# A one-core transformer block with a matrix exponential: vector work, an identity subtraction and two branches moved to other slots

## The chip, the cores and the metric

One NeuronCore of a Trainium2 chip runs the whole kernel. The metric is the device time of one launch in microseconds. All data is fp32.

## What is computed

```python
# x: (16, 128, 144), cond: (16, 144); C = 144, 16 heads of 9, FF = 576, RD = 64
ada = silu(c) @ W_ada + b_ada                      # six shifts, scales and gates per batch
h = layernorm(x) * (1 + scale_msa) + shift_msa
x = x + gate_msa * attention(h)                    # 16 heads, softmax over 128 positions
h = layernorm(x) * (1 + scale_mlp) + shift_mlp
x = x + gate_mlp * (gelu(h @ W_fc1 + b_fc1) @ W_fc2 + b_fc2)
U = qr(P).Q                                        # (144, 64)
A = skew(silu(cond) @ W.T + b)                     # 64 x 64 per batch
R = expm(A)
z = x @ U
out = x + (z @ R - z) @ U.T
```

## The kernel before

**The blocks.** TensorE (PE), VectorE (DVE), ScalarE (ACT) and GpSimd (POOL) each run a program of their own, written out by hand and tied together by semaphores. Each engine takes its instructions in the order in which they are written. The middle of the kernel is `attention(b)` for b = 0 to 17: in block b the scores of batch b, the softmax and the values of batch b-1 and the closing work (projection, gate, residual sum) of batch b-2 run side by side. A block has four quarters q = 0 to 3. The functions named below that take a number work for the batch of that number.

**The elimination.** The factor U is found by a Gauss elimination in 63 steps, numbers 0 to 62. Steps 0 to 2 stand ahead of the blocks, and the others sit one to a quarter (dictionary `STEPS`, which leaves out the last quarter of each fifth block). For step k, PE broadcasts rows of Z (`step_rows`, L1438 and L1442); then DVE does nine short operations (`eliminations`, L893 to L914); PE's next `step_rows` waits for the last of them, L914. PE thus hands a step to DVE in a quarter, and in the next quarter waits until it comes back, unless the work between has lasted longer.

**The matrix exponential.** In blocks 0 and 1 `generator_stage` on PE makes the entries of A (`generator_entries`, four matmuls of 504 columns in fp32, L1185 and L1186). ACT copies them out, and 63 DMAs put them in their places in A0. In block 7 PE makes the first power and two small products, which DVE reads with `any_over(0)` and `any_over(1)` (L831 to L835): the table `mod2r` and `flag`, which says whether more squarings are asked for. PE's `bank4_read(7)` waits for both before `inputs_T(9)` (L1314) writes the same PSUM bank 4. In blocks 12 to 15 the matrix is squared four times, and Xm then holds R.

**The moments.** `moments(n)` (L686 and L689) computes mean and variance of four batches of x for the first layer norm. It runs for n = 1, 2, 3 in blocks 0, 1, 2.

**The end of the blocks.** In block 17 PE and DVE each load `flag` into a register and branch (`more_squarings`); for this input the loop behind it isn't taken. `normalized_again(j)` on DVE (L871 and L873, two operations) prepares batch j for the MLP. PE turns it with `transposed_again(j)` (L1323 and L1324), and ACT (`modulated_main`, L516) and DVE (`modulated_rest`, L880) apply shift and scale; `transposed_again(j)` waits for both of batch j-1. The closing work of the last batch is `divided(15)` (L931, L932, writes ON), `normalized_T(15)` (L1408), two ACT copies to oT (L582, L583), `projection` (L1413), `gated(15)` (L920, writes tmp), the residual sum on POOL (L428), `statistics` and `variances` (L924, L939).

**Behind the blocks.** `products` on PE (L1564) multiplies Xm by UT in 16 matmuls. It waits for `s_R` from DVE and for `modulated_main` and `modulated_rest` of batches 0 to 3. DVE brings the result to M_all (L1071), and the MLP of 16 batches in four groups follows (`fc1_last` L1574 and L1577, `fc1_main` L1583, `fc1_rest` L1589, `fc2` L1599), and then the rotation.

Of the kernel before, what the change touches and what calls it, by code (L numbers as in the profile page):

```python
# [6 lines left out]
ALU = mybir.AluOpType  # L7
# [58 lines left out]
def adaln_block_then_rotation(nc, x, cond, W_qkv, b_qkv, W_proj, b_proj, W_fc1, b_fc1, W_fc2, b_fc2,  # L66
                              W_ada, b_ada, P, W, bvec, gates_dram, out):
    B, L, C = x.shape
# [3 lines left out]
    RD = P.shape[1]  # L72
# [6 lines left out]
    NC = B // 2  # L79
# [13 lines left out]
    with ExitStack() as ctx:  # L93
# [7 lines left out]
        bank = [banks[:, i, :] for i in range(8)]  # L101
# [18 lines left out]
        eye2 = sb("eye2", [128, RD])  # L120
# [44 lines left out]
        M_all = sb("M_all", [128, B // 2, C])  # L165
# [468 lines left out]
        def _(dve):  # L634
# [91 lines left out]
            def generator(part):  # L726
# [7 lines left out]
                if part == 2:  # L734
                    nc.vector.tensor_reduce(rowsq[:, :], A0[:, :, :], AX.X, ALU.add).then_inc(s_rsq, 1)

            def scaled(part):

# [97 lines left out]

            def more_squarings():
                dve.wait_ge(s_flag, 1)
                dve.wait_ge(s_Y, 1 + SQ)
                dve.wait_ge(s_X, 1 + SQ)  # L840
                asked = dve.value_load(flag[0:1, 0:1])
                with dve.If(asked > 0):
                    with dve.Fori(0, XSQ) as i:
# [15 lines left out]
                        dve.sem_inc(s_xs, 1)  # L859
                dve.sem_inc(s_R, 1)  # L860

# [109 lines left out]
            def attention(b):  # L971
                for q in range(4):
# [4 lines left out]
                    if q == 2 and b == MATRIX + 1:  # L977
                        scaled(0)
                    if q == 2 and b == POWER:
                        any_over(0)  # L980
                        any_over(1)
                    if q == 2 and b == HALVES:
# [20 lines left out]
                    if q == 3 and b == B + 1:  # L1003
                        more_squarings()
                        statistics(B - 1)
                    if q == 0 and b == B:
                        transposed_E()
                    if q % 2 == 1 and b in (B - 2, B - 1):
                        normalized_again(2 * (b - B + 2) + q // 2)
                    if q == 1 and b == B:  # L1010
                        scaled_UT()
                    if q == 3 and b == B:
                        U_copied()
                        dve.wait_ge(s_mod2r, 2)
                    if q == 3 and b in (7, 11, 15):
                        variances(b - 7, b - 3)
# [9 lines left out]
                    if q == 3 and b == HALVES:  # L1026
                        halves_joined(1)
                    if q == 0 and 0 <= b < 3:
                        moments(b + 1)
# [14 lines left out]
                    if q == 0 and b == POWER:  # L1044
                        scaled(2)
                    if q == 3 and b == 1:
                        dve.wait_ge(s_gld, 16)
# [12 lines left out]
            generator_weights(1)  # L1060
            generator_weights(2)
            generator_weights(3)
            eliminations(2)
            for b in range(0, B + 2):
                attention(b)

            def products_evacuated():

                dve.wait_ge(s_Mp, 1)
                for n in range(4):  # L1070
                    TT(M_all[:, 2 * n:2 * n + 2, :], bank[n][:, 0:2 * C].rearrange("p (s c) -> p s c", s=2),  # L1071
                       UT[:, :].rearrange("p (a c) -> p a c", a=1).to_broadcast([128, 2, C]), ALU.subtract).then_inc(s_M, 1)

# [51 lines left out]
        def _(pe):  # L1125
# [351 lines left out]
            def attention(b):  # L1477
# [21 lines left out]
                if weighing(b):  # L1499
                    values(b - 1, 0)  # L1500
                if not 0 <= b < ENTRIES:
                    generator_stage(b)
                if b == B:
                    U_parts(b, 1)
                step(b, 2)
                if 0 <= b < ENTRIES:
                    generator_stage(b)
                if closing(b):
                    bank5_read(b)
                    normalized_T(b - 2)  # L1510
                if b == B + 1:
                    transposed_again(2)
                if weighing(b):
                    scores_T(b - 1, 1)
                step(b, 3, projection if closing(b) else None)
                if b == B + 1:
                    more_squarings()
                    transposed_again(3)
# [180 lines left out]
```

## Time and profile before

| | us |
|---|---|
| three runs of the kernel | 306.15, 309.29, 315.15 |
| their median | 309.29 |
| the profiled execution, its own time | 306.15 |
| its span, first to last instruction | 304.4 |
| PE busy in it | 270.9 |
| DVE busy in it | 211.4 |
| ACT busy, POOL busy | 130.3, 105.1 |

The profiled execution is the fastest of the three. The span is 1.75 us shorter than its time. PE's mean granted clock in it was 0.982 of full speed. Busy times are sums over an engine; they overlap between engines.

### The profile page before, as it was taken

The page shows a single profiled execution, that of the slowest core. Times are in us where ns is not written, and L with a number is a line of the kernel's source. Part 1 is how long each engine was busy: PE and PEld are TensorE (multiplying, and loading weights), DVE is VectorE, ACT ScalarE, POOL GpSimd, SP SyncE. Part 2 cuts the span into 40 slices and gives each one's busy share as a digit, 9 for nine tenths or more (in the row PEclk, how much of TensorE's full clock was granted, in tenths as well). Part 3 has the DMA queues.
Part 4 walks back from the last instruction along what each step waited for, and adds up shares of the span by engine and source line. Part 5 has one row for each costly group of instructions (what it writes and reads, how often), then busy time and mean ns, then how long its engine had stood idle before and what let it go on. Part 6 is the DMA issues. An engine that isn't in the chain of part 4 may idle for free.

```text
span 304.4 us, 8835 instructions
## 1 busy us (share of the span) xinstructions
PE 270.9 (89%) x3215; PEld 196.3 (64%) x3215; DVE 211.4 (69%) x947; ACT 130.3 (43%) x274; POOL 105.1 (35%) x298
## 2 busy tenths in 40 slices
PE   1897999988999989989997898999888699999994
PEld 1666555666767767677775677777665434775983
DVE  6128876997787988899976776766784466732553
ACT  2114254545545544555544455554543245341221
POOL 7412242543432432455423234322334387300000
PEclk9999799999999999999999999999997989999999
DMA  7938000000000000000000000000000000000013
GB/s 212 252 69 278 37 8 7 11 10 8 3 2 2 3 0 2 2 4 3 2 2 3 0 2 2 3 2 3 2 3 0 2 2 0 4 0 0 2 41 116
DMA packets 9779, 8.44 MB, mean 28 GB/s; under 512 B 2064, under 2 KB 9334, under 8 KB 9608
## 3 DMA queue, kind: packets, MB, share of 16 engines
q1 hardware_dynamic: 9380, 7.11, 8.4%
q10 hardware_dynamic: 356, 0.75, 0.8%
q8 instruction: 27, 0.44, 0.6%
q14 instruction: 16, 0.13, 0.1%
HBM read 6.40 MB, written 1.20 MB: 25 GB/s over the span
## 4 chain that ended last, share of the span: by engine, by line
PE 73%; DVE 17%; issue 5%; ACT 2%; POOL 1%; ACTq 1%; DVEq 0%
PE banks L1438 6%; PE banks L1599 5%; PE banks L1328 5%; PE banks L1364 5%; PE banks L1333 5%; PE banks L1583 4%; PE banks L1329 4%; PE banks L1376 4%; PE banks L1196 4%; PE banks L1442 4%; PE banks L1392 4%; DVE qstk L967 2%; PE banks L1413 2%; PE banks L1402 2%; DVE cB L912 2%
## 5 line engine op out<-in xcount | busy, mean ns | idle before, releaser
L412 POOL TENSOR_TENSOR root<-rec,mhalf 128x1 f32<-128x1 f32 x63 | 34.5, 548 | 133.9 <-DVE Z L908 133.9
L967 DVE TENSOR_REDUCE qstk<-banks 128x8 f32<-128x1024 f32 x32 | 39.0, 1220 | 3.2 <-PE banks L1364 3.0
L551 ACT ACTIVATE E<-banks 128x1024 f32<-128x1024 f32 x32 | 32.8, 1025 | 6.5 <-PE banks L1376 6.1
L1438 PE MATMUL banks<-Z,ident 128*128 128x65 f32 x126 | 25.6, 286 | 7.5 <-DVE Z L914 7.0
L893 DVE RECIPROCAL rec<-banks 128x1 f32<-128x1 f32 x63 | 10.2, 162 | 31.5 <-PE banks L1442 28.2
L1438 PEld LDWEIGHTS banks<-Z,ident 128*128 128x128 f32 x126 | 19.5, 192 | 15.9 <-issue 10.5
L1376 PEld LDWEIGHTS banks<-QM,KT 32*128 32x128 f32 x512 | 17.4, 186 | 14.6 <-issue 14.6
L1376 PE MATMUL banks<-QM,KT 32*128 32x128 f32 x512 | 23.5, 298 | 1.2 <-issue 1.2
L1364 PE MATMUL banks<-KT,QT 32*128 32x128 f32 x512 | 23.2, 295 | 1.0 <-DVE wskT L714 0.9
L1442 PE MATMUL banks<-Z,ident 128*128 128x64 f32 (+62 forms) x126 | 22.9, 262 | 0.4 <-DVE Z L914 0.4
L1392 PE MATMUL banks<-E,V 128*32 128x128 f32 x512 | 21.1, 283 | 1.4 <-DVE tmp L920 0.7
L1364 PEld LDWEIGHTS banks<-KT,QT 32*128 32x128 f32 x512 | 17.3, 185 | 7.1 <-issue 7.1
L1442 PEld LDWEIGHTS banks<-Z,ident 128*128 128x128 f32 x126 | 19.2, 192 | 0.6 <-issue 0.6
L1333 PE MATMUL banks<-ident,qstk 128*128 128x128 f32 x128 | 19.2, 273 | 0.0
L1599 PE MATMUL banks<-wfc2a,gT 128*128 128x144 f32 x128 | 18.6, 288 | 0.0
L1599 PEld LDWEIGHTS banks<-wfc2a,gT 128*128 128x128 f32 x128 | 16.7, 190 | 2.3 <-issue 2.3
L908 DVE SCALAR_TENSOR_TENSOR Z<-banks,cG,Z 128x64 f32<-128x64 f32 x63 | 17.6, 279 | 0.0
L914 DVE SCALAR_TENSOR_TENSOR Z<-banks,cB,Z 128x63 f32<-128x63 f32 (+62 forms) x63 | 15.8, 251 | 2.2
L509 ACT ACTIVATE hT<-banks,mod 128x128 f32<-128x128 f32 (+1 forms) x32 | 12.5, 444 | 11.3 <-PE banks L1315 11.3
L1328 PE MATMUL banks<-wqkv,hT 128*128 128x432 f32 x32 | 16.9, 611 | 0.0
L1583 PE MATMUL banks<-hT1q,wfc1a 128*128 128x512 f32 x32 | 16.7, 620 | 0.0
L901 DVE TENSOR_SCALAR cG<-Z,rec,negmask 128x1 f32<-128x1 f32 x63 | 16.7, 265 | 0.0
(248 smaller groups left out, 606.2 us busy)
## 6 DMA issues: line engine op xcount, KB each, us to landing
gates<-gates_dram SPq DMA_DIRECT2D x1, 2304.0 KB, 9.9
x_all<-in_x_dram SPq DMA_DIRECT2D x4, 288.0 KB, 6.3
out_dram<-x_all SPq DMA_DIRECT2D x8, 144.0 KB, 2.0
wskew<-in_L_cond_W_dram SPq DMA_DIRECT2D x4, 283.5 KB
A<-v SPq DMA_DIRECT2D x63, 4.0 KB
wada<-in_L_cond_W_ada_dram ACTq DMA_DIRECT2D x1, 432.0 KB
wfc1a<-in_L_cond_W_fc_dram SPq DMA_DIRECT2D x1, 288.0 KB
wfc2a<-in_L_cond_W_fc_dram SPq DMA_DIRECT2D x1, 288.0 KB
```

The costliest lines, as they stand in the source:

```text
L412: link(nc.gpsimd.tensor_tensor(root[:, at], rec[:, at], mhalf[:, 0:1], ALU.pow))
L551: nc.scalar.activation(E[:, g, :, :, :].rearrange("p r j t -> p r (j t)"), scored(g), ACT.Exp).then_inc(s_E, 1)
L967: nc.vector.tensor_reduce(qstk[b % 2][:, 8 * g:8 * g + 8, D:D + 1].rearrange("p (j r) a -> p r (j a)", r=4), scored(g).rearrange("p r (j m ...
L1328: mm(bank[4][:, 0:3 * C], hT1[:, :], wqkv1[:, :], start=True, stop=False)
L1333: ins = pe.transpose(dst[:, 128 * j:128 * j + 128], stack[:, 4 * j:4 * j + 4, :].rearrange("p h s -> p (h s)"), ident[:, :])
L1364: ins = mm(bank[r][:, 128 * j:128 * j + 128], QT[rows, 2 * g + j, :], KT[b % 3][rows, 2 * g + j, :], start=True, stop=True)
L1376: ins = mm(bank[r][:, 128 * j:128 * j + 128], KT[b % 3][rows, 2 * g + j, :], QM[rows, 2 * g + j, :], start=True, stop=True)
L1392: ins = mm(bank[6][own, cols], weights[:, first:first + 32], E[:, g, 2 * (i % 2) + p, i // 2, :], start=(p == 0), stop=(p == 1))
L1438: mm(bank[7][:, cols], ident[:, k:k + 1].to_broadcast([128, 128]), Z[:, cols], start=True, stop=True).then_inc(s_Grow, 1)
L1442: mm(bank[7][:, cols], ident[:, k - 1:k].to_broadcast([128, 128]), Z[:, cols], start=True, stop=True).then_inc(s_Brow, 1)
L1583: mm(bank[k][:, :], wfc1a[:, 128 * k:128 * k + 128], hT1q[Q % 2][:, :], start=True, stop=False)
L1599: mm(dst, gT[Q % 2][:, k, cols], wfc2a[:, k, :], start=(k == 0), stop=False)
```

## The change

It moves work on DVE and PE to other places in their orders and changes one piece of arithmetic.

- DVE, ahead of the blocks: step 2 of the elimination stands ahead of the last copy of `generator_weights`.
- PE, blocks 0 and 1: `generator_stage(b)` stands ahead of `step(b, 2)`, and not behind it.
- DVE, blocks 0 to 2: `moments(b + 1)` goes from the end of quarter 0 to the end of quarter 1, behind that quarter's step and ahead of the maximum of the scores.
- DVE, block 7: `any_over(0)` goes from the head of quarter 2 to its end, `any_over(1)` to the end of quarter 3.
- DVE, blocks 14 to 16: the four `normalized_again` that were spread over the odd quarters of blocks 14 and 15 stand together at the end of block 16.
- PE and DVE, block 17: the load of `flag` and the branch stand ahead of `transposed_again(2)` and `projection` on PE, and ahead of `modulated_rest(2)` and `gated(15)` on DVE.
- DVE: the branch is followed by a subtraction of the identity from Xm (128x512), so that `products` gives (R - I) times U at once, and the four operations that made M_all as product minus UT become plain copies.

```diff
@@ VectorE
-            def more_squarings():
+            def more_squarings_then_R():
...
-                dve.sem_inc(s_R, 1)
+                TT(Xm[:, :, :], Xm[:, :, :], eye_c, ALU.subtract).then_inc(s_R, 1)
...
-                    if q == 2 and b == POWER:
-                        any_over(0)
-                        any_over(1)
...
-                        more_squarings()
                         statistics(B - 1)
...
-                    if q % 2 == 1 and b in (B - 2, B - 1):
-                        normalized_again(2 * (b - B + 2) + q // 2)
...
                         dve.wait_ge(s_mod2r, 2)
+                        for j in range(4):
+                            normalized_again(j)
+                    if q == 2 and b == B + 1:
+                        more_squarings_then_R()
...
-                    if q == 0 and 0 <= b < 3:
+                    if q == 1 and 0 <= b < 3:
                         moments(b + 1)
...
+                    if q >= 2 and b == POWER:
+                        any_over(q - 2)
...
-                    TT(M_all[:, 2 * n:2 * n + 2, :], bank[n][:, 0:2 * C].rearrange("p (s c) -> p s c", s=2),
-                       UT[:, :].rearrange("p (a c) -> p a c", a=1).to_broadcast([128, 2, C]), ALU.subtract).then_inc(s_M, 1)
+                    nc.vector.tensor_copy(M_all[:, 2 * n:2 * n + 2, :].rearrange("p s c -> p (s c)"),
+                                          bank[n][:, 0:2 * C]).then_inc(s_M, 1)
@@ TensorE
-                if not 0 <= b < ENTRIES:
-                    generator_stage(b)
+                generator_stage(b)
...
                 step(b, 2)
-                if 0 <= b < ENTRIES:
-                    generator_stage(b)
...
                 if b == B + 1:
+                    more_squarings()
                     transposed_again(2)
...
                 if b == B + 1:
-                    more_squarings()
                     transposed_again(3)
```

The first place is TensorE in block 0, from the second half of the scores (writes `banks` from KT and QT) to the end of the block. The rows that read wskT are `generator_entries`, and those that read Z are `step_rows` of steps 5 and 6. Before:

```order
L1364 MATMUL banks<-KT,QT 128x128 x8
L1438 MATMUL banks<-Z,ident 128x65
L1442 MATMUL banks<-Z,ident 128x60
L1185 MATMUL banks<-wskT,sP 16x504
L1186 MATMUL banks<-wskT,sP 16x504
L1185 MATMUL banks<-wskT,sP 16x504
L1186 MATMUL banks<-wskT,sP 16x504
L1438 MATMUL banks<-Z,ident 128x65
L1442 MATMUL banks<-Z,ident 128x59
L1333 MATMUL banks<-ident,qstk 128x128 x4
```

With the change, whose line numbers are two higher here:

```order
L1366 MATMUL banks<-KT,QT 128x128 x8
L1187 MATMUL banks<-wskT,sP 16x504
L1188 MATMUL banks<-wskT,sP 16x504
L1187 MATMUL banks<-wskT,sP 16x504
L1188 MATMUL banks<-wskT,sP 16x504
L1440 MATMUL banks<-Z,ident 128x65
L1444 MATMUL banks<-Z,ident 128x60
L1440 MATMUL banks<-Z,ident 128x65
L1444 MATMUL banks<-Z,ident 128x59
L1335 MATMUL banks<-ident,qstk 128x128 x4
```

The four matmuls stood between the rows of two steps; now the two steps' rows stand next to each other.

The second place is VectorE in block 7, the end of quarter 3: the last row of the step in that quarter, the gate (tmp), the variances (mv), and the maximum of the next block's scores (qstk). Before:

```order
L912 SCALAR_TENSOR_TENSOR cB<-c,w,cG 128x1
L914 SCALAR_TENSOR_TENSOR Z<-banks,cB,Z 128x31
L920 TENSOR_TENSOR tmp<-banks,gates 128x144
L939 BN_AGGR mv<-stats 128x2 x4
L967 TENSOR_REDUCE qstk<-banks 128x4x2
```

With the change:

```order
L914 SCALAR_TENSOR_TENSOR cB<-c,w,cG 128x1
L916 SCALAR_TENSOR_TENSOR Z<-banks,cB,Z 128x31
L922 TENSOR_TENSOR tmp<-banks,gates 128x144
L941 BN_AGGR mv<-stats 128x2 x4
L836 TENSOR_REDUCE nsc<-banks 32x1
L837 CAST flag<-nsc 1x1
L969 TENSOR_REDUCE qstk<-banks 128x4x2
```

The two operations that write `flag` came here from the head of quarter 2, a step and a half earlier.

The third place is VectorE at the end of block 16 and in block 17, from the copies of U to ON. Before:

```order
L960 COPY U<-banks 128x64
L962 TENSOR_SCALAR U2m<-banks,group 128x64 x4
L924 BN_STATS stats<-x_all 128x6
L880 TENSOR_SCALAR hT2q<-banks,mod2r 128x128
L931 RECIPROCAL rsum<-banks 128x16
L932 TENSOR_TENSOR ON<-banks,rsum 128x144
```

With the change:

```order
L964 TENSOR_SCALAR U2m<-banks,group 128x64 x4
L873 TENSOR_SCALAR xnq<-x_all,mv,rstd 128x128
L875 TENSOR_SCALAR xrq<-x_all,mv,rstd 128x4x16
L873 TENSOR_SCALAR xnq<-x_all,mv,rstd 128x128
L875 TENSOR_SCALAR xrq<-x_all,mv,rstd 128x4x16
L873 TENSOR_SCALAR xnq<-x_all,mv,rstd 128x128
L875 TENSOR_SCALAR xrq<-x_all,mv,rstd 128x4x16
L873 TENSOR_SCALAR xnq<-x_all,mv,rstd 128x128
L875 TENSOR_SCALAR xrq<-x_all,mv,rstd 128x4x16
L926 BN_STATS stats<-x_all 128x6
L882 TENSOR_SCALAR hT2q<-banks,mod2r 128x128
L933 RECIPROCAL rsum<-banks 128x16
```

Eight operations, the four `normalized_again`, now stand ahead of `statistics(14)`, `modulated_rest(0)` and `divided(15)`.

## Rows read from the trace of the kernel before

**Rows 1.** The page: PE clock granted in 40 slices, and shares of the last chain

```profile
PEclk9999799999999999999999999999997989999999
...
PE 73%; DVE 17%; issue 5%; ACT 2%; POOL 1%; ACTq 1%; DVEq 0%
```

**Rows 2.** Timeline, block 0: start us, us, engine, instruction, idle before and releaser

```profile
35.29 0.43 PE L1438 MATMUL banks<-Z,ident 128*128 128x65 f32 x2
...
35.87 1.02 PE L1185 MATMUL banks<-wskT,sP 128*16 128x504 f32 x2
...
39.35 0.43 PE L1438 MATMUL banks<-Z,ident 128*128 128x65 f32 x2
...
40.04 0.17 DVE L893 RECIPROCAL rec<-banks 128x1 f32<-128x1 f32 x1 [1.68 <-PE banks L1442]
...
41.74 0.41 PE L1438 MATMUL banks<-Z,ident 128*128 128x65 f32 x2 [0.41 <-DVE Z L914]
```

**Rows 3.** Timeline of PE, block 1, the rows of two steps

```profile
47.16 0.44 PE L1438 MATMUL banks<-Z,ident 128*128 128x65 f32 x2
...
51.88 0.43 PE L1438 MATMUL banks<-Z,ident 128*128 128x65 f32 x2
```

**Rows 4.** Timeline of DVE, block 2, moments(3), a step and a maximum

```profile
57.07 0.93 DVE L686 BATCH_NORM_STATS2 stats<-x_all 128x6 f32<-128x144 f32 x4
58.04 0.38 DVE L689 BATCH_NORM_AGGREGATE mv<-stats 128x2 f32<-128x6 f32 x4
58.55 0.17 DVE L893 RECIPROCAL rec<-banks 128x1 f32<-128x1 f32 x1
...
60.52 1.21 DVE L967 TENSOR_REDUCE qstk<-banks 128x8 f32<-128x1024 f32 x1
```

**Rows 5.** Timeline, block 7 and the head of block 8

```profile
120.50 0.14 DVE L835 CAST flag<-nsc 1x1 int32<-1x1 f32 x1
...
124.48 0.27 PE L1314 MATMUL banks<-ident,xn 128*128 128x128 f32 x1
...
125.61 1.20 DVE L967 TENSOR_REDUCE qstk<-banks 128x8 f32<-128x1024 f32 x1
```

**Rows 6.** Timeline, end of block 15: normalized_again(3), the sum on POOL, the variances

```profile
227.03 0.34 DVE L871 TENSOR_SCALAR xnq<-x_all,mv,rstd 128x128 f32<-128x128 f32 x1
227.20 0.52 POOL L428 TENSOR_TENSOR x_all<-x_all,tmp 128x144 f32<-128x144 f32 x1 [1.74 <-DVE tmp L920]
...
227.69 0.37 DVE L939 BATCH_NORM_AGGREGATE mv<-stats 128x2 f32<-128x6 f32 x4
```

**Rows 7.** Timeline: normalized_again(0) in block 14, then block 17 and products

```profile
210.02 0.34 DVE L871 TENSOR_SCALAR xnq<-x_all,mv,rstd 128x128 f32<-128x128 f32 x1
...
210.50 1.22 DVE L967 TENSOR_REDUCE qstk<-banks 128x8 f32<-128x1024 f32 x1
...
235.88 0.41 DVE L880 TENSOR_SCALAR hT2q<-banks,mod2r 128x128 f32<-128x128 f32 x1 [0.33 <-PE banks L1324]
...
236.91 0.31 DVE L932 TENSOR_TENSOR ON<-banks,rsum 128x144 f32<-128x144 f32 x1
...
239.08 0.31 DVE L920 TENSOR_TENSOR tmp<-banks,gates 128x144 f32<-128x144 f32 x1 [0.54 <-PE banks L1414]
...
241.39 1.48 PE L1564 MATMUL banks<-UT,Xm 64*64 64x144 f32 x32 [1.53 <-DVE hT2q L880]
...
242.91 1.55 DVE L1071 TENSOR_TENSOR M_all<-banks,UT 128x288 f32<-128x288 f32 x4 [1.80 <-PE banks L1564]
...
244.70 1.56 PE L1583 MATMUL banks<-hT1q,wfc1a 128*128 128x512 f32 x2
```

**Rows 8.** One tile's and one line's instructions: count, ns min/median/max, first and last start

```profile
L1452 PEldq TENSOR_LOAD <-flag x1: 487/487/487, 238.5 to 238.5; - x1
...
L723 DVE TENSOR_TENSOR A<-A,upper x1: 682/682/682, 87.0 to 87.0; 128x512 f32<-128x512 f32 x1
```

**Rows 9.** A stretch: length, busy PE, PEld, DVE, ACT, POOL, granted clock, DMA share, GB/s

```profile
30.00:34.00 4.00, 4.00 (x14) 2.62 (x14) 3.68 (x22) 0.67 (x3) 0.88 (x3) 0.57 0.24 99
```

More of the change, by code:

```diff
@@ L735, in generator @@
                     nc.vector.tensor_reduce(rowsq[:, :], A0[:, :, :], AX.X, ALU.add).then_inc(s_rsq, 1)
+            eye_c = eye2[:, :].rearrange("p (a n) -> p a n", a=1).to_broadcast([128, NC, RD])
             def scaled(part):
@@ L840, in more_squarings @@
                 dve.wait_ge(s_X, 1 + SQ)
-                asked = dve.value_load(flag[0:1, 0:1])
-                with dve.If(asked > 0):
+                more_squarings = dve.value_load(flag[0:1, 0:1])
+                with dve.If(more_squarings > 0):
                     with dve.Fori(0, XSQ) as i:
@@ L1061, in _ @@
             generator_weights(2)
+            eliminations(2)
             generator_weights(3)
-            eliminations(2)
             for b in range(0, B + 2):
```

## The prediction

> **What bounds the kernel now.** I read the page first. In the chain that ended last PE has 73% and DVE 17% [rows 1]: PE is the bound, with an elimination step of DVE in the way where PE has nothing else to do. So the question for each move is not how busy an engine is, but what PE has between the rows of one step and the rows of the next. The timeline of block 0 gives the length of a step [rows 2]. PE begins a step's rows at 39.35, DVE begins its nine operations at 40.04 (0.69 later), and PE begins the next rows at 41.74 (1.70 later). A step and its return thus take 2.3 to 2.4 us; I take 2.35. Other PE work between two steps hides as much of that as it lasts. The third view is the granted clock: three stretches of the page stand below full speed [rows 1], the first at 0.57 for 4 us [rows 9].
>
> **Blocks 0 and 1, the generator.** PE begins step 5's rows at 35.29, the four generator matmuls at 35.87 and step 6's rows at 39.35 [rows 2]. So the generator lasts about 3.5 us and hides step 5 completely: DVE then sat idle for 1.68 us until PE's rows came [rows 2]. With the change the generator takes the place of step 5's rows, 35.3 to 38.8. Then come step 5's rows, and step 6's rows have nothing in front of them but that step: 38.8 + 2.35 = 41.15 against 39.35, **+1.8 us**. What PE does behind it is as before. In block 1 the first half of `scores_T` also stands between the two steps. Before, step 9's rows begin at 47.16 and step 10's at 51.88 [rows 3], 4.72 apart. After, step 9 begins 3.5 later than 47.16 and step 10 another 2.35 later, at 53.0, and `scores_T` fits in the wait: **+1.1 us**. Step 2 of the elimination and the last weight copy only change places in front of block 0. The first scores wait for the copy, the first step's rows for the step, and PE needs both; I take nothing, with 0.6 to either side, a fraction of a step.
>
> **Blocks 0 to 2, the moments.** One `moments` lasts from 57.07 to 58.42, 1.35 us [rows 4]. In block 2 it stands ahead of a step for whose rows DVE would wait anyway: the step begins at 58.55, 0.13 after it. Behind that step DVE has no idle time up to the maximum at 60.52 [rows 4], nor at the next step. Moved there, `moments(3)` pushes maximum and next step by its full length and leaves a hole where it was: **+1.3 us**. In blocks 0 and 1 the move costs nothing while the generator stands in front of the next step: PE's rows come later than DVE is done. That cover goes if the generator turned out shorter.
>
> **Block 7, any_over.** The two operations that write `flag` ended at 120.64 [rows 5], almost 4 us before PE came to `inputs_T(9)` at 124.48, which waits for them. After the move they stand behind the quarter's step, gate and variances, where DVE now starts the next maximum, at 125.61 [rows 5]. Two operations, the last of 0.14 with its predecessor linked to it, end at about 125.95; with 0.14 to cross to PE, `inputs_T(9)` begins at 126.1. That is 1.6 later, and the scores of block 8 and their maximum stand behind it on PE and DVE; a tenth less, since the transposes no longer queue behind others: **+1.5 us**. Queued behind PE's wait are also the next step's rows, so no other path gets around it.
>
> **Block 15, the variances.** `normalized_again(3)` stood from 227.03 to 227.69 ahead of the variances [rows 6], on which POOL and then the scales of U wait. They come up to 0.66 earlier, but POOL's sum of x holds POOL until 227.72 [rows 6], so POOL begins only 0.4 earlier: **-0.4 us**. The other three `normalized_again` hid in idle time of DVE and give nothing, at most 0.5 each.
>
> **Blocks 16 and 17.** A pair takes 0.48 us alone (210.02 to 210.50) [rows 7], and 0.66 while POOL works [rows 6]. POOL has little to do at the end of block 16, so I take 4 x 0.48 = 1.9, and 2.6 as the upper end. DVE was idle for 0.33 ahead of `modulated_rest(0)` [rows 7], which so comes 1.5 later. From there to ON it took 1.03 [rows 7], of which PE's answer is a part; some 0.65 is DVE's own, by an operation of 0.41 and a short one (an estimate). ON comes 1.1 later, and with the 0.4 from block 15, 0.7 later than before. Then PE: its load of `flag` takes 0.487 [rows 8], up to 0.95 with the branch, and it waits for oT. It now stands with `transposed_again(2)` between ON's way to oT and `projection`. Before, the transpose ran while ACT copied, and the load stood behind `projection`. That adds 0.95 for the load and 0.35 for the transposes, 1.3 in all (0.85 if the branch is free). So tmp comes at 239.08 + 2.0. From tmp to `products` (239.08 to 241.39) [rows 7] the way through POOL's sum, statistics, variances and `modulated_rest(3)` stays: **+2.0 us, the 0.4 counted**. The new subtraction costs 0.68, by a DVE operation of two 128x512 inputs [rows 8]. It runs while PE loads its own flag and turns batch 2, and costs 0.68 at most where that cover is gone. The copies into M_all replace four operations that end at 244.46, while `products` and `fc1_last` keep PE until 244.70 [rows 7]. Had they cost nothing, `fc1_main` would not start earlier; were they twice as long, PE would wait some 0.2 for the first and DVE would be 1.5 late.
>
> On the price of the pairs the trace shows 0.48 without POOL and 0.66 beside it [rows 6, 7]. The Trainium skill, page "SBUF — State Buffer", section "SBUF: two separate sides", says why: DVE's two-port operations and POOL share one port pair, and one of them blocks for a whole instruction. By that rule 1.9 becomes 2.6 only where POOL is at work, and the sum 0.7 more.
>
> **The sum.** 1.8 + 1.1 + 1.3 + 1.5 + 2.0 = 7.7 us. On the profiled execution's own 306.15 (span 304.4) that is 313.9, or 2.5% slower. Its time is 3.1 below the median of the three runs, which would give 317.0. I take the middle, **315.5 us**.
>
> **Rivals.**
>
> *More time at the lower clock.* The change opens gaps on PE: 1.7 us in block 0, 1.1 in block 1, 1.4 in block 7, and more in block 17. The stretch at 0.57 shows the price [rows 9]: 4 us there do what 2.3 us do at full speed, so each new one costs up to 1.7. 0.57 is a mean in which most of the stretch ran at 1.2 GHz. For it: the low stretches on the page stand at the start and in blocks 16 and 17, where PE waits most. Against it: waits of 0.4 in each block left the clock alone. One or two more stretches give 7.7 + 1 to 3 us, so 317 to 319. The Trainium skill, page "TensorE: Matmul & The Clock Gate", section "Part 1: The HAM clock gate", has the throttled level as the default that activity releases; by it the new gaps speak for this case.
>
> *Part of the waits is absorbed.* If `any_over`, `moments(3)` or the end turns out to lie beside a slower path, terms of 1.3 to 2.0 drop out. With two of them gone the sum is about 4.5 us, 1.5%: 312. For it: in most blocks DVE and PE are late by turns, and what is late by 1.3 us on one can meet slack on the other. Against it: DVE shows no idle time behind that step of block 2 [rows 4], and in block 7 the wait is on PE itself [rows 5].
>
> *Not slower.* The other side comes by the clock. If the shifted work no longer falls into the three low stretches of the page, up to 1.7 us each, 5 us, come back, and of 7.7 some 2.7 remain: 310.5, within 2%. It decides at three lost stretches; with one or two the result stays slower. Below the time before it gets only if the terms are half as large as well. Against it: the gaps in front of those stretches stay, and the change adds to them.
>
> *The change doesn't do what it says* would be the loop behind the branch being taken or the generator still hidden; the order of the instructions leaves no room for either.
>
> **How the numbers follow.** The forecast, with the terms as summed (6 to 9.5 us), has 0.50. More low clock has 0.18, partly absorbed 0.20, not slower by the clock 0.08; 0.04 is left for what I don't see, a gain at block 15 and the end included. Their times are 313.5 to 317.5, 317 to 320, 311 to 313, and 309 to 311. The range of 8 in 10 goes from 310 to 320: it takes in the bounds of the pairs (+0.7), the subtraction (+0.7) and the branch (-0.5), and the distance of the profiled run to the median. About 2% (6 us) is what a measurement of this kernel can tell from no change. Most of the forecast and all of the low clock lie above that, absorbed and not slower below: slower by over 2% 0.62, within 2% 0.32, faster by over 2% 0.06.
>
> **What would show it.** In the profile after: PE idle for about 1.6 us ahead of step 6's rows in block 0 and 1 us in block 1, with DVE L893 no longer idle for 1.68 there; the maximum in block 2 right behind `moments(3)`; PE idle ahead of `inputs_T(9)` in block 7, released by DVE's `flag`; ON some 1.1 us later behind the copies of U, and `projection` behind the load. Wrong would be: a PE without these waits, a step and its return well under 2.3 us, or an `inputs_T(9)` that starts on time. If the waits are there and the time is not, look at the granted clock.

## Result: slower by 4.45%, outside the range on the long side

| | executions | median, us | ratio |
|---|---|---|---|
| before | 4 | 312.22 (306.15 to 317.53) | |
| changed | 4 | 324.81 (320.20 to 330.26) | 1.0445 [1.0337, 1.0554] |
| changed, measured again later | 6 | 323.88 (320.19 to 328.15) | 1.0317 [1.0206, 1.0428] |

315.5 was forecast, with 310 to 320 as the range. The sign was right, the size was not. A ratio compares only executions within 1.5% of the fastest of their kernel, and so leaves out those that lost most to the clock, while medians and means in this text are over all executions. For the changed kernel seven executions of the first measurement are on record, and the ratio 1.0445 is that of four of them to two of the kernel before (306.15 and 309.29). By the means over all executions the change costs 324.2 against 313.1 us, 3.5%. For the kernel before, 82 executions are on record with their clock (81 beside the experiments, and the profiled one): median 313.1, mean 313.1, from 306.15 to 317.73. The three executions shown ahead of the prediction had a median of 309.29, and the profiled one was the fastest of all.

The page of the changed kernel: the clock row in 40 slices, and the shares of the last chain. They answer to [rows 1].

```profile
PEclk9998967985999999959999999999999769999999
...
PE 70%; DVE 20%; issue 6%; ACT 2%; POOL 1%; ACTq 1%; DVEq 0%
```

PE lost 3% of the chain to DVE, as new waits on DVE's steps would have it. But look at the clock row: dips stand at slices 6 and 7 (43 to 53 us), at 9 and 10 (70 to 81 us) and at 18 (139 to 145 us), where [rows 1] had 9s.

The timeline of the changed kernel at the four places in blocks 0, 1, 2 and 7 (start, length, engine, instruction, idle time before it and its releaser). Its lines answer to [rows 2 to 5]; L1440 is the step's rows (L1438 before), L895 the step on DVE (L893 before).

```profile
37.57 1.01 PE L1188 MATMUL banks<-wskT,sP 128*16 128x504 f32 x2
38.51 0.43 PE L1440 MATMUL banks<-Z,ident 128*128 128x65 f32 x2
39.20 0.17 DVE L895 RECIPROCAL rec<-banks 128x1 f32<-128x1 f32 x1 [2.00 <-PE banks L1444]
40.90 0.41 PE L1440 MATMUL banks<-Z,ident 128*128 128x65 f32 x2 [1.74 <-DVE Z L916]
...
56.72 0.43 PE L1440 MATMUL banks<-Z,ident 128*128 128x65 f32 x2
59.10 0.41 PE L1440 MATMUL banks<-Z,ident 128*128 128x65 f32 x2 [1.08 <-DVE Z L916]
...
67.71 0.93 DVE L686 BATCH_NORM_STATS2 stats<-x_all 128x6 f32<-128x144 f32 x4
68.67 0.38 DVE L689 BATCH_NORM_AGGREGATE mv<-stats 128x2 f32<-128x6 f32 x4
68.97 1.19 DVE L969 TENSOR_REDUCE qstk<-banks 128x8 f32<-128x1024 f32 x1
70.26 1.20 PE L1378 MATMUL banks<-QM,KT 32*128 32x128 f32 x16 [1.53 <-issue]
...
138.20 0.14 DVE L837 CAST flag<-nsc 1x1 int32<-1x1 f32 x1
138.59 0.43 PE L1316 MATMUL banks<-ident,xn 128*128 128x128 f32 x1 [1.51 <-DVE flag L837]
140.47 1.23 DVE L969 TENSOR_REDUCE qstk<-banks 128x8 f32<-128x1024 f32 x1 [2.13 <-PE banks L1366]
```

All four waits are there and have the forecast size: 1.74 us ahead of step 6's rows, 1.08 ahead of step 10's, the maximum right behind `moments(3)` with PE idle for 1.53 behind it, and 1.51 ahead of `inputs_T(9)`, released by `flag`. One figure more deserves a look: the transpose at 138.59 takes 0.43 us, and in [rows 5] it took 0.27. The stalls are as forecast; the work behind them is slower.

Windows over the changed kernel (length, busy PE with its count, granted clock, DMA share, GB/s):

```profile
38.00:43.00 5.00, 3.11 (x32) 1.00 0.03 7
43.00:53.00 10.00, 9.74 (x66) 0.50 0.03 6
53.00:70.00 17.00, 14.23 (x155) 0.99 0.03 8
71.00:80.00 9.00, 8.71 (x64) 0.50 0.04 10
80.00:138.00 58.00, 52.19 (x717) 0.99 0.01 2
139.00:145.00 6.00, 6.00 (x42) 0.50 0.00 0
...
255.00:265.00 10.00, 6.89 (x49) 0.50 0.00 0
```

Behind three of the four waits TensorE ran at 1.2 GHz, for 10, 10 and 7 us; behind the one at 59.10 it did not. I matched the start of all 63 elimination steps in both traces. The distance grows at no other place before block 16:

| place | by the wait, us | by the stretch at 0.50, us |
|---|---|---|
| block 0, step 6 | 1.5 | |
| block 1 | 1.1 | 4.6 |
| block 2 and 3 | 1.24 | 4.0 |
| blocks 7 and 8 | 1.5 | 3.3 |

From block 8 to step 62 it stays 17.3 us, to 0.01. So in this execution (span 323.8 us, mean clock 0.935) 5.3 us are waits and 11.9 are the clock. In a shorter execution of the same kernel, that of e18's trace (span 318.4, clock 0.955), the distance at step 62 is 11.9 us: 5.5 of waits and 6.4 of clock.

### The profile page after: what moved, and what is told of

Its sections match the earlier page's. It is cut to its first block, busy times and chain, and to the rows that moved or that the text cites. A ratio compares the mean times of both kernels' runs of the same rounds, so it can differ in the third digit from the quotient of the medians.

```text
span 323.8 us, 8835 instructions
## 1 busy us (share of the span) xinstructions
PE 282.6 (87%) x3215; PEld 204.5 (63%) x3215; DVE 212.7 (66%) x948; ACT 130.7 (40%) x274; POOL 105.0 (32%) x298
## 4 chain that ended last, share of the span: by engine, by line
PE 70%; DVE 20%; issue 6%; ACT 2%; POOL 1%; ACTq 1%; DVEq 0%
PE banks L1330 6%; PE banks L1440 6%; PE banks L1366 5%; PE banks L1598 5%; PE banks L1335 5%; PE banks L1331 5%; PE banks L1582 4%; PE banks L1198 4%; PE banks L1378 4%; PE banks L1444 3%; PE banks L1394 3%; DVE qstk L969 2%; DVE cB L914 2%; PE banks L1415 2%; PE banks L1404 2%
## 5 line engine op out<-in xcount | busy, mean ns | idle before, releaser
L895 DVE RECIPROCAL rec<-banks 128x1 f32<-128x1 f32 x63 | 10.3, 164 | 46.0 <-PE banks L1444 43.0
L1440 PE MATMUL banks<-Z,ident 128*128 128x65 f32 x126 | 26.6, 295 | 9.2 <-DVE Z L916 8.7
L1440 PEld LDWEIGHTS banks<-Z,ident 128*128 128x128 f32 x126 | 20.3, 201 | 18.5 <-issue 12.0
L1378 PE MATMUL banks<-QM,KT 32*128 32x128 f32 x512 | 24.2, 305 | 2.4 <-issue 2.4
L1366 PE MATMUL banks<-KT,QT 32*128 32x128 f32 x512 | 24.8, 310 | 1.7 <-DVE wskT L714 1.6
L1444 PE MATMUL banks<-Z,ident 128*128 128x64 f32 (+62 forms) x126 | 24.0, 272 | 0.4 <-DVE Z L916 0.4
L1366 PEld LDWEIGHTS banks<-KT,QT 32*128 32x128 f32 x512 | 18.4, 197 | 8.3 <-issue 8.3
L1394 PE MATMUL banks<-E,V 128*32 128x128 f32 x512 | 21.9, 292 | 1.4 <-ACT E L551 0.7
L1444 PEld LDWEIGHTS banks<-Z,ident 128*128 128x128 f32 x126 | 20.3, 202 | 0.6 <-issue 0.6
L1335 PE MATMUL banks<-ident,qstk 128*128 128x128 f32 x128 | 20.1, 282 | 0.0
L1330 PE MATMUL banks<-wqkv,hT 128*128 128x432 f32 x32 | 19.9, 709 | 0.0
L543 ACT ACTIVATE qstk<-banks 128x144 f32<-128x144 f32 x16 | 4.9, 309 | 32.2 <-PE banks L1331 32.2
L1331 PE MATMUL banks<-wqkv,hT 128*128 128x432 f32 x32 | 17.5, 633 | 0.0
```

Of the source, the lines that this page charges most:

```text
L1330: mm(bank[4][:, 0:3 * C], hT1[:, :], wqkv1[:, :], start=True, stop=False)
L1331: mm(bank[4][:, 0:3 * C], hT2[:, :], wqkv2[:, :], start=False, stop=True).then_inc(s_qkv, 1)
L1335: ins = pe.transpose(dst[:, 128 * j:128 * j + 128], stack[:, 4 * j:4 * j + 4, :].rearrange("p h s -> p (h s)"), ident[:, :])
L1366: ins = mm(bank[r][:, 128 * j:128 * j + 128], QT[rows, 2 * g + j, :], KT[b % 3][rows, 2 * g + j, :], start=True, stop=True)
L1378: ins = mm(bank[r][:, 128 * j:128 * j + 128], KT[b % 3][rows, 2 * g + j, :], QM[rows, 2 * g + j, :], start=True, stop=True)
L1394: ins = mm(bank[6][own, cols], weights[:, first:first + 32], E[:, g, 2 * (i % 2) + p, i // 2, :], start=(p == 0), stop=(p == 1))
```

## Experiments

Half-clock time below is 2 x (1 - mean clock) x span, the time that a mean clock under 1 stands for at 1.2 GHz; it is a mean over the executions of a kernel.

| kernel | n | median, us | mean, us | half-clock, us | ratio to before |
|---|---|---|---|---|---|
| before (all) | 82 | 313.1 | 313.1 | 26 | |
| changed (all) | 13 | 322.4 | 324.2 | 35 | 1.0445; 1.0317 |
| e1 generator | 10 | 314.7 | 314.3 | 22 | 0.9996 [0.9922, 1.0070] |
| e2 moments | 10 | 314.1 | 314.0 | 24 | 0.9989 [0.9925, 1.0053] |
| e3 any_over | 10 | 313.7 | 313.4 | 24 | 1.0046 [0.9976, 1.0115] |
| e4 end | 10 | 314.7 | 314.2 | 25 | 1.0088 [1.0041, 1.0136] |
| e5 changed, four waits filled | 5 | 321.0 | 320.0 | 20 | 1.0393 [1.0290, 1.0497] |
| e6 before, filled | 10 | 305.65 | 306.2 | 0 | 0.9932 [0.9888, 0.9975] |
| e7 seven waits added | 4 | 333.3 | 333.2 | 61 | 1.0794 [1.0688, 1.0899] |
| e8 the same, filled | 4 | 320.0 | 320.5 | 20 | 1.0401 [1.0226, 1.0577] |
| e9 before, filled with less | 4 | 304.06 | 304.4 | 1 | 0.9791 [0.9678, 0.9905] |
| e10 changed, all filled | 4 | 314.2 | 314.1 | 2 | 1.0108 [0.9998, 1.0218] |
| e11 generator, filled | 4 | 306.5 | 306.4 | 1 | 0.9848 [0.9750, 0.9946] |
| e12 moments, filled | 4 | 305.2 | 305.7 | 0 | 0.9829 [0.9712, 0.9945] |
| e13 changed, all filled, mended | 10 | 312.26 | 312.8 | 1 | 1.0112 [1.0060, 1.0164] |
| e14 end, filled | 10 | 306.9 | 307.4 | 1 | 0.9911 [0.9853, 0.9969] |
| e15 order of step 2, filled | 4 | 304.2 | 304.9 | 0 | 0.9837 [0.9707, 0.9968] |
| e16 any_over, filled | 4 | 308.2 | 308.2 | 1 | 0.9895 [0.9661, 1.0129] |
| e17 = e9 again | 6 | 304.10 | 304.5 | 1 | 0.9790 [0.9719, 0.9861] |
| e18 = changed again | 6 | 323.88 | 323.7 | 35 | 1.0317 [1.0206, 1.0428] |

### Each part alone: e1 to e4

Each is the kernel before with one group of the diff's edits. For e1, as an example:

```
-                if not 0 <= b < ENTRIES:
-                    generator_stage(b)
+                generator_stage(b)
                 step(b, 2)
-                if 0 <= b < ENTRIES:
-                    generator_stage(b)
```

> The kernel before with one edit of the change: the generator stages of blocks 0 to 15 stand ahead of elimination step 2 instead of behind it. Theory A (stall plus clock): TensorE waits 1.7 us more in block 0 and about 1.1 us in block 1, as in the changed kernel, and a stretch at 0.50 of the clock follows in block 1, which costs another 3 to 5 us: ratio 1.018 to 1.028, some 6 to 8 us more. Rival B (stall only, the clock varies by chance from run to run): 2.9 us more, ratio 1.009.

> The kernel before with one edit: the moments of blocks 0, 1, 2 are asked for one sub-block later. Theory A: 1.3 us of wait at block 2 (TensorE idle at its inputs_T) and a stretch at 0.50 of the clock of 6 to 9 us behind it, worth 3 to 4.5 us: together 4 to 6 us, ratio 1.014 to 1.019. Rival B: 1.3 us, ratio 1.004. In the clock row of the page theory A wants a dip at about 65 to 75 us that the kernel before has not.

> The kernel before with one edit: the two halves of any_over in block 7 stand behind the sub-blocks 2 and 3 instead of both in sub-block 2. Theory A: 1.5 us of wait at TensorE's inputs_T of block 9 and a stretch at a lower clock of about 6 to 10 us behind it (from about 125 us on), worth 3 us more: 4 to 5 us, ratio 1.013 to 1.017. Rival B: 1.5 us, ratio 1.005.

> The kernel before with the edits at its end: the normalizations again moved to block 16, the squarings' branch moved to sub-block 2 of block 17 with the subtraction of the identity, and the copies into M_all. Nothing before block 15 changes. Both theories: 1.5 to 2.5 us more (the clock already falls in blocks 16 and 17 of the kernel before), ratio 1.005 to 1.008; if the stretches at the lower clock also get longer there, up to 4 us.

No ratio of e1 to e3 reached theory A. e4 came out near its expectation (1.0088 against 1.005 to 1.008). The intervals of e2 and e3 contain both 1 and rival B (1.004 and 1.005), and that of e1 contains 1 and excludes rival B's 1.009. The waits were nevertheless there: in e1's trace step 6 comes 1.5 us later against the steps before it and step 10 another 1.0, and PE idles for 1.73 ahead of step 6's rows. Theory A as I had put it (this wait, this stretch behind it) fell with e1: no low stretch stands in block 1 of its trace. Others stand at 78 us and at 115 us, behind waits that the kernel before has too, and where the trace before has no dip. The traces of e2 and e3 do have a stretch where theory A asked for it: from 64 to 68 us, behind PE's wait of 1.53 (step 16 then comes 1.5 us later still), and from 126 to 133.5 us, behind `inputs_T(9)` (3.4 us). But e4, which changes nothing ahead of block 15, has stretches at 75 and 164 us too. The executions of one kernel spread over 6 to 10 us here, so that a wait of 1 to 3 us doesn't show in a ratio. Another measure was needed, with the clock held.

### The clock held up: e5 to e8

The filling is matrix products of `ident` by itself into unused columns of bank 6 ahead of an instruction that waits:

```
+            def fill(at):
+                for _ in range(FILL.get(at, 0)):
+                    mm(bank[6][:, 400:512], ident[:, :], ident[:, 0:112], start=True, stop=True)
```

e5 has `FILL = {(0, 3): 7, (1, 3): 4, ("scores_T", 2): 6, ("inputs", 7): 6}` in the changed kernel, e6 has 14 places in the kernel before. e7 adds to the kernel before

```
+                    if q == 2 and b in (5, 6, 8, 10, 11, 12, 13):
+                        for n in range(3):
+                            nc.vector.tensor_reduce(idle_out[:, 4 * b + n:4 * b + n + 1], eye8[:, :, :], AX.XY, ALU.add)
```

and e8 fills these waits of e7 by `{(b, 3): 7}`.

> The changed kernel with idle-time work for TensorE and nothing else: 7, 4, 6 and 6 matrix products of the identity by itself (128x112, f32, results never read) right ahead of the four new waits: step 6 in block 0, step 10 in block 1, the second scores_T of block 2, inputs_T(9) in block 7. They take about 1.3, 0.8, 1.1 and 1.1 us at the full clock, less than the waits, so they delay next to nothing. Theory A (the four new waits cost 5.6 us by themselves, and the clock that falls after them costs the rest): the mean time at half clock per run falls from about 35 us to that of the kernel before (26 us) or less, and the ratio from 1.045 to 1.020 to 1.028. Rival B (the clock falls in the changed kernel for another reason, or falls by chance): time at half clock stays at 35 us and the ratio at 1.04 or above.

> The kernel before with such products in its own waits of TensorE: 2 to 6 of them ahead of the first scores and of step 3, of step 3 of blocks 2, 3, 6, 7, 8, of the transposes in blocks 6, 10, 11, 16, 17 and of the products. Theory A: the time at half clock falls from 26 us a run to 10 us or less and the kernel gets faster than before, ratio 0.975 to 0.985. Rival B: the clock does not follow the work in these gaps, and the products cost what they stick out: ratio 1.00 to 1.01.

> The price of a wait by itself: the kernel before with three more VectorE reductions over 128x512 (0.68 us each, results never read) ahead of its elimination in sub-block 2 of blocks 5, 6, 8, 10, 11, 12 and 13, so that TensorE waits about 1.8 us more at the step that follows. By the stall alone (rival B): 7 x 1.8 = 12.6 us, ratio 1.04. Theory A: each wait is followed by 3.4 to 10 us at half clock, worth 1.7 to 4 us: 10 to 25 us more on top, ratio 1.07 to 1.12.

> The same seven waits, each with 7 products of the identity on TensorE ahead of the step that waits (1.3 us of it). The stalls stay (12.6 us); theory A: the clock stays up, ratio 1.03 to 1.045, well below that of the same waits without them. Rival B: the same ratio as without them.

The clock rows of e7 and of e8:

```profile
PEclk9998999997996959985997698999999559999999
```

```profile
PEclk9998899999999999999997899999999979999999
```

The same seven waits cost 8.4 us by the means with the filling in (320.5 against 312.0 of the kernel before in that comparison, at equal half-clock time), and 12.7 us more without it, for 40 us more at half clock: 0.31 us for each. TensorE does more work in e8 and is done sooner. So in these kernels the clock's share is caused by PE's waits. The stalls alone were 1.2 us each, less than the 1.8 expected. e6 settled the rest: clock 1.00 in all ten executions, median 305.65. Its ratio, 0.9932, missed the expected 0.975 to 0.985; by the means over all executions it is 0.981 (306.2 against 312.0). Some fillings also stuck out: with fewer of them e9 has a mean of 304.4. e5 came out between the theories, nearer to B by its ratio: half-clock time fell from 35 to 20 us, but the time only from 324 to 320, and the ratio missed theory A's range. Its filling in block 7 started late, and blocks 16 and 17 were not filled: its trace still has 10 us at half clock from 246 on.

### Stalls alone, at the full clock: e9 to e16

e9 is e6 with 3 products for 6 in block 10 and 4 for 6 ahead of `products`. The others are the changed kernel, or one part of it, with the filling of e9 and a filling in each new wait. e13 differs from e10 in two numbers and in a place:

```
-    ('inputs', 7): 6, ('again', 2): 4, 'products': 6
+    ('inputs', 7): 2, 'squarings': 4, 'products': 5      # 'squarings': ahead of the branch in block 17
```

> The kernel before with filling products as in e6_before_filled, with fewer where they stuck out: 3 in place of 6 ahead of inputs_T in block 10, 4 in place of 6 ahead of the products. Theory A: the clock stays at 1.00 in nearly every execution and 0.5 to 1 us of e6's span goes: span 302.5 to 303.3, ratio 0.97 to 0.99 to the kernel before, and a spread of its executions of under 1% (the kernel before spreads over 3%). Rival: with fewer products the clock falls again in some executions, and the median is that of e6 or longer.

> The changed kernel with the products in both its new waits and those of the kernel before, and in the waits of its last two blocks: the clock taken out of the comparison. Theory A: clock 0.99 to 1.00, and the span longer than that of e9_before_tuned by what the stalls alone cost, 7 us by the sum of the prediction's terms (7.7) less what the fillings change: 309 to 311.5 us, ratio about 1.00 to the kernel before. Rival B (the stalls cost more than the prediction's terms and the clock less): at a clock of 1.00 still 315 us or more.

> The move of the generator stages alone, both kernels' waits filled, so at a clock of 1.00: the prediction's terms are 1.8 + 1.1 = 2.9 us over e9_before_tuned; the shift of the elimination steps in the single edit was 2.6. Expected 2.3 to 3.0 us; if the fill sticks out, up to 3.5.

> The move of the moments alone, filled likewise: the prediction's term is 1.3 us over e9_before_tuned, the shift measured in the single edit 1.5. Expected 1.0 to 1.8 us, all of it at block 2. Against this: nothing over e9, if the time comes back in a later wait.

> The changed kernel filled as in e10, with the two fillings corrected that stuck out there: that of block 7 (2 products in place of 6, since they can only start after VectorE has read the bank) and that of block 17, which now stands ahead of the branch and not behind its wait (4 products), 5 in place of 6 ahead of the final products. If the prediction's sum is right: span 309 to 310 us at a clock of 0.99 or more, 7.0 to 8.0 us over e9_before_tuned (301.9), against 9.4 in e10. Rival (the stalls really cost 9 us or more): 311 us.

> The edits at the end alone (normalizations again, branch, subtraction, copies), filled: the prediction's terms are 2.0 less 0.4 us = 1.6 over e9_before_tuned. Expected 1.5 to 2.3 us; if the branch ahead of two pairs of transposes costs more than the prediction's sum said, 2.5 to 3.2 us.

> The one edit not yet run by itself: on VectorE elimination step 2 stands ahead of the last copy of weights. Filled as e9_before_tuned. The prediction took it as nothing, 0.6 us either way: -0.6 to +0.6 us over e9. Rival: the first scores wait for the later copy, +0.7 us.

> The move of any_over alone, filled as e9_before_tuned with 2 products in the new wait (which leaves about 1 us of it open): the prediction's term is 1.5 us. Expected 1.4 to 1.8 us at a clock of 1.00; if the clock falls behind the part of the wait that is left open, 3 to 5 us.

e9's span is 301.9 us, below its expected range, its median 304.06, and its ratio 2.1% below the kernel before. e10 gave 9.4 us over e9's span, of which I read about 2 as filling that stuck out, and e13 tested that: 312.26 against 304.06 by the medians, **8.2 us**, just above the expected 7.0 to 8.0. (e13's profiled span of 311.6 has one short dip at 225 us, worth 1.5; its other executions run from 309.8 to 312.8.) e11 gives 2.4 us, e12 1.1. e14 and e16 need care: in their profiled executions the first steps already come 2.7 us later than in e9, ahead of every edit. Behind that, e14 adds 5.4 - 2.8 = 2.6 us and e16 4.4 - 2.8 = 1.6. e15 puts step 3 later by 0.38 and adds no more. e14's 2.6 lies above its expected 1.5 to 2.3, in the range named for a dearer branch. That expectation took block 15's 0.4 off twice (the prediction's own term for the end was 2.0), and 0.3 of the 2.6 is filling, as shown below for e13.

The end at the full clock, in e9:

```profile
235.00 0.31 DVE L932 TENSOR_TENSOR ON<-banks,rsum 128x144 f32<-128x144 f32 x1
...
237.17 0.31 DVE L920 TENSOR_TENSOR tmp<-banks,gates 128x144 f32<-128x144 f32 x1 [0.54 <-PE banks L1414]
...
239.41 1.21 PE L1584 MATMUL banks<-UT,Xm 64*64 64x144 f32 x32
```

and in e13, with its fillings (L1422):

```profile
240.71 0.34 DVE L873 TENSOR_SCALAR xnq<-x_all,mv,rstd 128x128 f32<-128x128 f32 x1
240.96 0.31 DVE L875 TENSOR_SCALAR xrq<-x_all,mv,rstd 128x64 f32<-128x64 f32 x1
241.18 0.34 DVE L873 TENSOR_SCALAR xnq<-x_all,mv,rstd 128x128 f32<-128x128 f32 x1
...
243.43 0.31 DVE L934 TENSOR_TENSOR ON<-banks,rsum 128x144 f32<-128x144 f32 x1
...
244.28 1.04 PE L1422 MATMUL banks<-ident 128*128 128x112 f32 x8
244.74 0.69 DVE L862 TENSOR_TENSOR Xm<-Xm,eye 128x512 f32<-128x512 f32 x1 [0.50 <-issue]
245.99 0.30 PE L1325 MATMUL banks<-ident,xnq 128*128 128x128 f32 x1 [0.67 <-issue]
...
246.93 0.31 DVE L922 TENSOR_TENSOR tmp<-banks,gates 128x144 f32<-128x144 f32 x1
...
249.01 1.21 PE L1584 MATMUL banks<-UT,Xm 64*64 64x144 f32 x32 [0.29 <-DVE hT2q L882]
```

From ON to tmp there are 2.17 us in e9 and 3.50 in e13: the load of `flag` and the transposes in between cost 1.33. The subtraction (0.69) lies beside PE's branch and is hidden. So are the fillings here: from the second transpose of ON to `transposed_again(2)` the changed kernel without filling takes as long (254.47 to 256.30 us, against 244.17 to 245.99).

### The two ends once more: e17 and e18

> The kernel of e9_before_tuned once more, with more rounds: its interval reached from 0.968 to 0.990. Expected 0.975 to 0.983 with an interval below 0.985 as a whole, since the clock of the kernel before is at half for 20 to 27 us of an average execution and this one's for 1 us.

> The changed kernel itself once more, beside many runs of the kernel before on the same chip, to get the mean time at half clock of both from more than seven executions. Theory A: 33 to 38 us at half clock against 24 to 28 us of the kernel before, and a ratio of 1.035 to 1.045: 8.4 us of stalls and 3 to 5 us of clock. Rival B (the seven executions were unlucky): time at half clock as in the kernel before, ratio 1.025 to 1.03.

e17 repeats e9 at 0.979, with an interval up to 0.9861 (expected was below 0.985): the kernel before with 40 useless products is the best version here. Both intervals lie below 1, but neither lies below 0.98 as a whole. e18 confirms 35 us of half-clock time (28 for the kernel before on that chip); its ratio lies below theory A's 1.035, and the interval holds rival B's 1.025 to 1.03 as well, so that the ratio doesn't tell them apart and the half-clock time does. Its trace is the most telling of the study. The changed kernel again, the waits of blocks 0 and 1, then windows:

```profile
41.17 0.41 PE L1440 MATMUL banks<-Z,ident 128*128 128x65 f32 x2 [1.73 <-DVE Z L916]
...
54.69 0.41 PE L1440 MATMUL banks<-Z,ident 128*128 128x65 f32 x2 [1.07 <-DVE Z L916]
```

```profile
43.00:53.00 10.00, 9.59 (x89) 1.00 0.03 6
68.00:71.00 3.00, 3.00 (x26) 0.52 0.03 7
133.00:139.00 6.00, 5.63 (x41) 0.50 0.01 3
249.00:259.00 10.00, 6.64 (x51) 0.50 0.01 2
```

The wait at 41 us is the same to 0.01 us as in the first trace of this kernel, yet from 43 to 53 us TensorE ran at the full clock here and at half there (89 matmul records against 66). A wait makes a low stretch possible, not certain, and the same program meets different ones from execution to execution. The Trainium skill, page "TensorE: Matmul & The Clock Gate", section "Part 1: The HAM clock gate", says the same of a start: the chip's watch on activity runs on its own time and not from the kernel's first instruction, so that one kernel counts different numbers of slow matmuls. The two traces would fit the same thing in the middle of a kernel; that this is the reason, no run here shows.

## Why the prediction missed

The means of all executions split the loss: 324.2 - 313.1 = 11.1 us. With the clock held up it is 312.75 - 304.44 (e13; e9 and e17 together) = 8.3. The other 2.7 us are clock: the lower clock costs 11.4 us in the changed kernel (35 us of it, 324.2 against 312.8) and 8.7 in the kernel before (26 us, 313.1 against 304.4), 0.33 us for each us at half clock. The filling itself sticks out a little in both, and e13 ran on another chip than e9 and e17 (which, on two chips, agree to 0.1 us), so the split holds to about 1 us.

| term | predicted | measured at the full clock (e13 against e9) |
|---|---|---|
| block 0, generator (with the order of step 2) | 1.8 | 1.7 |
| block 1, generator | 1.1 | 1.0 |
| block 2, moments | 1.3 | 1.25 |
| block 7, any_over | 1.5 | 1.7 |
| end, block 15 counted in | 2.0 | 2.4 (0.3 of it filling) |
| sum | 7.7 | 8.05 by the traces, 8.2 by the medians |

**The stalls** were right: each place, each size within 0.4 us, and the sum within 0.5. The order of step 2 is not nothing: e15 has 0.4, inside the bound of 0.6, and in e13 it is part of block 0's 1.7. Block 15's -0.4 was right (the variances come 0.58 earlier against the neighbours, 244.40 - 17.29 = 227.11 against 227.69 in [rows 6]). In the changed kernel without filling it lasts: counted from step 60, the tmp of batch 14 comes at 15.34 us in both its traces and at 15.76 in e9. In e13 only 0.1 of it is left, because a filling (L1422) holds PE when ON is ready:

```profile
236.96 0.31 DVE L934 TENSOR_TENSOR ON<-banks,rsum 128x144 f32<-128x144 f32 x1
237.24 0.70 PE L1422 MATMUL banks<-ident 128*128 128x112 f32 x4
237.77 0.27 PE L1410 MATMUL banks<-ident,ON 128*128 128x128 f32 x1
```

and in the changed kernel without it:

```profile
247.73 0.31 DVE L934 TENSOR_TENSOR ON<-banks,rsum 128x144 f32<-128x144 f32 x1
248.19 0.30 PE L1410 MATMUL banks<-ident,ON 128*128 128x128 f32 x1
```

From ON to its transpose it is 0.81 us and 0.46. That is 0.3 of the end's 0.4 too many, and without it the sum by the traces is about 7.7.

Within the end, ON came 1.3 later against the copies of U, forecast 1.1; ON to tmp took 1.33 more, forecast 1.3. The pairs took 0.47 to 0.48 each, and the four copies into M_all 1.55, as the subtractions did [rows 7]. POOL did nothing beside these pairs, so the 0.66 of the port rule didn't arise.

**The step that failed** is the sum's base and what was left out of it: "On the profiled execution's own 306.15 ... I take the middle, 315.5". The kernel before has 313.1 as its median. 313.1 + 8.3 + 2.7 = 324.1. Of the 8.6 us from 315.5 to there, 5.3 are the base (313.1 + 7.7 = 320.8), 0.6 the terms (half of it filling in e13), and 2.7 the clock, for which the sum had no term. The first is the clock as well. The profile had 0.982 as its granted clock, 11 us at half clock, where an average execution has 26; I read that number and took it as the kernel's, when it belonged to the execution.

**The rival that came true** is "more time at the lower clock", and it was given 0.18, a price of "up to 1.7" each and a count of one or two. The price per us was about right: 1.7 for 4 us is 0.43, and the runs give 0.31 to 0.33 by the means, 0.46 in block 1 of the first trace. Its sum for one or two stretches, 1 to 3 us, holds the 2.7 of the average execution; its time of 317 to 320 missed by the base. The length of a stretch was wrong: it was taken from a stretch of [rows 9] of less than 4 us, and the new ones lasted 10, 10 and 7. The argument against it ("waits of 0.4 in each block left the clock alone") spoke of waits a quarter as long as the new ones. "Not slower", by lost low stretches, did not come true for the whole. e1 to e3 had 2 to 4 us less of half-clock time than the kernel before, and their ratios hide their waits; whether that is more than chance, ten executions each don't show. "Part absorbed" is refuted by e13. What decides whether a given wait is followed by a low stretch stays open; moving the whole kernel in time wasn't tried.

## What to carry to other kernels

Before a sum is made against a profiled execution, see how that execution's granted clock and time stand among others of the same kernel; where TensorE bounds it and the times spread by several per cent, the clock is a term of its own, and the least slowed execution is a poor base. Price a new TensorE wait of 1 to 2 us as its length plus a chance of 3 to 10 us at half clock, at 0.3 us or more for each us. To measure edits of 1 to 3 us in such a kernel, fill TensorE's waits with useless products first: the spread falls from 11.6 us to 2.4, and the filled kernel may itself be the faster one.

## What was not expected of the hardware

- Useless matmuls made the kernel 2.1% faster by the ratio and 2.8% by the means (e9, e17), by taking the half-clock time from 26 us to 1.
- Two traces of one kernel, with the same wait of 1.73 to 1.74 us, ran the next 10 us at 2.4 and at 1.2 GHz (e18 and the first trace).
- At the head of the span the granted clock read 1.00 in two traces in which TensorE ran at different speeds. In e9 and in e16 the window from 18 to 25 us has 50 and 27 matmul records at that reading:

```profile
18.00:25.00 7.00, 7.00 (x50) 1.00 0.21 56
```

```profile
18.00:25.00 7.00, 7.00 (x27) 1.00 0.06 14
```

The same group of four transposes there takes 0.66 us in e9 (21.05) and 1.11 in e16 (22.12). So by its durations the array of e16 still ran at half clock at 23 us, and nothing in the clock row says so; its first steps come 2.7 us later, as those of e14 do. There the durations of a known matmul told the clock, and the row didn't.
